# Key blocks of a two-pass attention: low parts formed on GpSimd in the first pass, both parts kept in DRAM

**Profile.** The page is one execution under the profiler, slowest core; times in us unless marked ns, Lnnn a source line. Parts: engine busy times, 40 slices in busy tenths (PEclk is TensorE's granted clock), DMA queues, the critical chain, the costliest instruction groups (busy, mean ns, idle before and its releaser), DMA issues. The chain is left out here.

```text
span 2470.5 us, 33454 instructions
## 1 busy us (share of the span) xinstructions
PE 2346.7 (95%) x13256; PEld 1536.9 (62%) x13256; DVE 1898.3 (77%) x2481; ACT 1011.4 (41%) x1443; POOL 152.1 (6%) x112
## 2 busy tenths in 40 slices
PE   5999999999999899999999999999998999979887
PEld 4666666666666455555555545555555988868676
DVE  4788888888888898888888888888874777562676
ACT  3333333333332455555555555555533234323322
POOL 0000010010010210000000000000012000005100
PEclk9999999999999899999999999999999999989898
DMA  3232322332332332222222322222211000051100
GB/s 130 92 111 103 111 107 94 120 111 90 120 112 81 132 96 85 87 87 86 87 87 80 93 78 87 86 86 87 86 58 34 1 2 1 1 173 70 47 1 18
DMA packets 109564, 198.55 MB, mean 80 GB/s; under 512 B 11872, under 2 KB 24160, under 8 KB 109408
## 3 DMA queue, kind: packets, MB, share of 16 engines
q1 hardware_dynamic: 109408, 196.40, 23.8%
HBM read 119.56 MB, written 76.81 MB: 79 GB/s over the span
## 5 line engine op out<-in xcount | busy, mean ns | idle before, releaser
L305 DVE TENSOR_REDUCE maxima<-sc 128x2 f32<-128x1024 f32 x512 | 603.4, 1221 | 160.7 <-PE sc L372 160.7
L525 DVE TENSOR_TENSOR sums<-sums,probs 128x1024 f32<-128x1024 f32 x496 | 607.7, 1225 | 125.7 <-ACT probs L567 121.2
L567 ACT ACTIVATE probs<-sc 128x1024 f32<-128x1024 f32 x512 | 497.5, 1027 | 417.4 <-PE sc L595 416.6
L607 PE MATMUL po<-probs,v 128*64 128x512 f32 x2048 | 467.5, 598 | 0.0
L592 PE MATMUL sc<-q,k_hi 64*128 64x512 f32 x2048 | 424.1, 411 | 17.1 <-DVE k_lo L492 17.0
L346 PE MATMUL work<-ctxT,wk 128*128 128x512 f32 x1152 | 301.0, 406 | 8.2 <-POOL ctxT L295 8.2
L607 PEld LDWEIGHTS po<-probs,v 128*64 128x64 f32 x2048 | 135.7, 136 | 267.1 <-issue 219.0
L357 PE MATMUL work<-wv,ctxT 128*128 128x512 f32 x1152 | 300.1, 405 | 0.0
L592 PEld LDWEIGHTS sc<-q,k_hi 64*128 64x128 f32 x2048 | 195.1, 188 | 162.8 <-issue 90.1
L346 PEld LDWEIGHTS work<-ctxT,wk 128*128 128x128 f32 x1152 | 207.6, 189 | 94.1 <-issue 46.2
L357 PEld LDWEIGHTS work<-wv,ctxT 128*128 128x128 f32 x1152 | 207.2, 188 | 85.9 <-issue 46.5
(11 more groups left out here) (235 smaller groups left out, 2318.5 us busy)
## 6 DMA issues: line engine op xcount, KB each, us to landing
keys<-k_out SPq DMA_DIRECT2D x128, 256.0 KB, 2.0
values<-v_out SPq DMA_DIRECT2D x32, 1024.0 KB, 4.3
k_raw<-keys SPq DMA_DIRECT2D x128, 256.0 KB, 3.4
v<-values SPq DMA_DIRECT2D x128, 256.0 KB, 2.7
ctx_raw<-in_ctx SPq DMA_DIRECT2D x16, 768.0 KB, 4.8
w_raw<-in_L_attn_w SPq DMA_DIRECT2D x8, 1024.0 KB, 14.0
w_chunk<-in_L_ffn_w_gate SPq DMA_DIRECT2D x16, 176.0 KB, 2.8
quantised_gate<-w_chunk SPq DMA_DIRECT2D x16, 176.0 KB, 2.9
```

The source lines that it names most:

```text
L305: dve.tensor_reduce(t.maxima[:, j, qt, :, g], sc[:, m % 2], AX.X, ALU.max).then_inc(sc_free, 1)
L525: dve.tensor_tensor(s, s, probs[:, i % PS], ALU.add).then_inc(sum_dve, 1)
L567: act.activation(probs[:, i % PS], sc[:, i % SS], ACT.Exp, scale=SCALE).then_inc(p_done, 1)
L607: mm = pe.matmul(po[heads_of(h), :], v[:, pair % VS, kt, heads_of(h)], probs[:, i % PS, h, :], start=(n == 0), stop=(n == PER - 1))
```

**Timings so far.**

| what | before |
|---|---|
| median of 3 runs | 2473.17 us (2473.03 to 2475.51) |
| profiled execution, its own time | 2472.2 us |
| its span | 2470.5 us |
| busy shares of the span | PE 95%, DVE 77%, ACT 41%, POOL 6% |
| 400 to 880 us: busy | PE 469.82, DVE 394.94, ACT 164.89, POOL 53.81 of 480 us; granted clock 0.99; DMA share 0.31, 108 GB/s |
| 1100 to 1500 us: busy | PE 393.52, DVE 341.08, ACT 222.21, POOL 0.00 of 400 us; granted clock 0.99; DMA share 0.28, 86 GB/s |
| first scores of the second phase / last | 819.7 us / 1811.1 us |
| key tile to DRAM / from DRAM, 256 KB each, x128 | 2.0 us / 3.4 us to landing |

**Computes.**

```python
b, n, h, d = 1, 512, 16, 64                       # 8 pairs of heads, G = 8
q = (layernorm(x) @ Wq).reshape(b, n, h, d).transpose(0, 2, 1, 3)
k = (context @ Wk).reshape(b, -1, h, d).transpose(0, 2, 1, 3)    # context: (1, 8192, 384)
v = (context @ Wv).reshape(b, -1, h, d).transpose(0, 2, 1, 3)
sim = jnp.einsum('bhid,bhjd->bhij', q, k) * d ** -0.5
attn = jax.nn.softmax(sim, axis=-1)
out = jnp.einsum('bhij,bhjd->bhid', attn, v).transpose(0, 2, 1, 3).reshape(b, n, h * d)
x = x + out @ Wo + bo
```

**Modification.** The first phase now keeps the rounded key tile in four buffers, GpSimd forms the low part of each key tile (plain minus rounded) in between its context subtractions, and both are stored, each to a DRAM tensor of its own, once the low part is there. The plain tile stays in SBUF, in two buffers. The second phase loads both parts straight into the tiles that TensorE reads, in three buffers each; its rounding on ScalarE and its subtraction on VectorE are gone, as are their semaphores. A key buffer is reloaded once the scores that read it are done.

```diff
@@ -252,12 +252,14 @@
         sb = lambda name, shape, dt=F32: ctx.enter_context(nc.sbuf_tensor(name, shape, dt))
         sem = lambda name: passing(nc, t, name)
         ctxT = sb("ctxT", [P, 2, 2, CT, SB], F32R)
-        k_hi = sb("k_hi1", [P, 3, SB], F32R)
-        k_out = sb("k_out", [P, KEY_SLOTS, SB])
+        k_hi = sb("k_hi1", [P, KEY_SLOTS, SB], F32R)
+        k_lo = sb("k_lo1", [P, KEY_SLOTS, SB], F32R)
+        k_out = sb("k_out", [P, 2, SB])
         v_out = sb("v_out", [P, 2, G, KT, P])
         work = ctx.enter_context(nc.psum_tensor("work", [P, WORK_BANKS, 512], F32))
         sc = ctx.enter_context(nc.psum_tensor("sc1", [P, 2, 2, SB], F32))
         ctx_hi, ctx_lo = sem("ctx_hi"), sem("ctx_lo")
+        k_lo_done = sem("k_lo1_done")
         work_full, work_free, k_hi_done = sem("work_full"), sem("work_free"), sem("k_hi1_done")
         sc_full, sc_free = sem("sc1_full"), sem("sc1_free")
         JOBS = 2 * G
@@ -271,8 +273,9 @@
             for j in range(NSB):
                 for g in range(G):
                     pair = j * G + g
-                    sp.wait_ge(work_free, key_job(j, g) + 1)
-                    sp.dma_start(t.keys[g, j], k_out[:, pair % KEY_SLOTS, :]).then_inc(t.k_stored[pair % KEY_SLOTS], 16)
+                    sp.wait_ge(k_lo_done, pair + 1)
+                    sp.dma_start(t.keys_hi[g, j], f32(k_hi[:, pair % KEY_SLOTS, :])).then_inc(t.k_stored[pair % KEY_SLOTS], 16)
+                    sp.dma_start(t.keys_lo[g, j], f32(k_lo[:, pair % KEY_SLOTS, :])).then_inc(t.k_stored[pair % KEY_SLOTS], 16)
                     if g == 1 and 1 <= j < NSB - 1:
                         sp.wait_ge(ctx_lo, j + 1)
                         sp.dma_start(t.ctx_raw[:, (j + 1) % 2], t.ctx_blocks[j + 1]).then_inc(t.ctx_loaded[(j + 1) % 2], 16)
@@ -283,17 +286,29 @@
                                      v_out[:, j % 2, half * KT:(half + 1) * KT].rearrange("p g k d -> p g (k d)"))\
                           .then_inc(t.v_stored[j % 2][half], 16)
             for b in range(KEY_SLOTS):
-                sp.wait_ge(t.k_stored[b], 16 * (PAIRS // KEY_SLOTS))
+                sp.wait_ge(t.k_stored[b], 32 * (PAIRS // KEY_SLOTS))
             for b in range(2):
                 for half in range(2):
                     sp.wait_ge(t.v_stored[b][half], 16 * (NSB // 2))
 
         @block.gpsimd
         def _(pool):
-            for j in range(NSB):
+            def context_lo(j):
                 pool.wait_ge(ctx_hi, j + 1)
                 pool.tensor_tensor(ctxT[:, j % 2, 1], t.ctx_raw[:, j % 2], f32(ctxT[:, j % 2, 0]), ALU.subtract)\
                     .then_inc(ctx_lo, 1)
+
+            context_lo(0)
+            for j in range(NSB):
+                for g in range(G):
+                    pair = j * G + g
+                    pool.wait_ge(work_free, key_job(j, g) + 1)
+                    if pair >= KEY_SLOTS:
+                        pool.wait_ge(t.k_stored[pair % KEY_SLOTS], 32 * (pair // KEY_SLOTS))
+                    pool.tensor_tensor(k_lo[:, pair % KEY_SLOTS, :], k_out[:, pair % 2, :], f32(k_hi[:, pair % KEY_SLOTS, :]),
+                                       ALU.subtract).then_inc(k_lo_done, 1)
+                    if g == 3 and j + 1 < NSB:
+                        context_lo(j + 1)
 
         @block.vector
         def _(dve):
@@ -317,12 +332,13 @@
                 for g in range(G):
                     pair, w = j * G + g, key_job(j, g)
                     act.wait_ge(work_full, w + 1)
-                    if pair >= 3:
-                        act.wait_ge(sc_full, (pair - 2) * TT)
-                    act.activation(k_hi[:, pair % 3, :], work[:, w % WORK_BANKS, :], ACT.Copy).then_inc(k_hi_done, 1)
                     if pair >= KEY_SLOTS:
-                        act.wait_ge(t.k_stored[pair % KEY_SLOTS], 16 * (pair // KEY_SLOTS))
-                    act.activation(k_out[:, pair % KEY_SLOTS, :], work[:, w % WORK_BANKS, :], ACT.Copy).then_inc(work_free, 1)
+                        act.wait_ge(sc_full, (pair - KEY_SLOTS + 1) * TT)
+                        act.wait_ge(t.k_stored[pair % KEY_SLOTS], 32 * (pair // KEY_SLOTS))
+                    act.activation(k_hi[:, pair % KEY_SLOTS, :], work[:, w % WORK_BANKS, :], ACT.Copy).then_inc(k_hi_done, 1)
+                    if pair >= 2:
+                        act.wait_ge(k_lo_done, pair - 1)
+                    act.activation(k_out[:, pair % 2, :], work[:, w % WORK_BANKS, :], ACT.Copy).then_inc(work_free, 1)
                     half, kt = divmod(g, KT)
                     w = value_job(j, g)
                     act.wait_ge(work_full, w + 1)
@@ -369,7 +385,7 @@
                         pe.wait_ge(sc_free, m - 1)
                     for h in range(2):
                         r = heads_of(h)
-                        mm = pe.matmul(sc[:, m % 2, h, :], t.q[r, 0, g, qt * P:(qt + 1) * P], k_hi[r, pair % 3, :],
+                        mm = pe.matmul(sc[:, m % 2, h, :], t.q[r, 0, g, qt * P:(qt + 1) * P], k_hi[r, pair % KEY_SLOTS, :],
                                        start=True, stop=True)
                     mm.then_inc(sc_full, 1)
 
@@ -390,9 +406,8 @@
         sb = lambda name, shape, dt=F32: ctx.enter_context(nc.sbuf_tensor(name, shape, dt))
         sem = lambda name: t.semaphores.enter_context(nc.semaphore(name))
         KS, VS, PS, SS = 3, 4, 8, 3
-        k_raw = sb("k_raw", [P, KS, SB])
         v = sb("v", [P, VS, KT, P])
-        k_hi, k_lo = sb("k_hi", [P, 2, SB], F32R), sb("k_lo", [P, 2, SB], F32R)
+        k_hi, k_lo = sb("k_hi", [P, KS, SB], F32R), sb("k_lo", [P, KS, SB], F32R)
         probs = sb("probs", [P, PS, 2, N])
         SUMS = 2
         sums = sb("sums", [P, 2, SUMS, 2, N])
@@ -408,7 +423,6 @@
         po = ctx.enter_context(nc.psum_tensor("po", [P, N], F32))
         pl = ctx.enter_context(nc.psum_tensor("pl", [P, N], F32))
         k_in, v_in = ([sem(f"{n}_in{b}") for b in range(s)] for n, s in (("k", KS), ("v", VS)))
-        k_hi_done, k_lo_done = sem("k_hi_done"), sem("k_lo_done")
         columns_zero, columns_done, rows_full, rows_done, pick_done, ones_done = (
             sem(n) for n in ("columns_zero", "columns_done", "rows_full", "rows_done", "pick_done", "ones_done"))
         sc_full, p_done, pv_done = sem("sc_full"), sem("p_done"), sem("pv_done")
@@ -441,8 +455,9 @@
             for n in range(PAIRS):
                 g, j = divmod(n, NSB)
                 if n >= KS:
-                    sp.wait_ge(k_lo_done, n - KS + 1)
-                sp.dma_start(k_raw[:, n % KS], t.keys[g, j]).then_inc(k_in[n % KS], 16)
+                    sp.wait_ge(sc_full, (n - KS + 1) * KT)
+                sp.dma_start(f32(k_hi[:, n % KS]), t.keys_hi[g, j]).then_inc(k_in[n % KS], 16)
+                sp.dma_start(f32(k_lo[:, n % KS]), t.keys_lo[g, j]).then_inc(k_in[n % KS], 16)
                 if n >= VS:
                     sp.wait_ge(pv_done, (n - VS + 1) * KT)
                 sp.dma_start(v[:, n % VS].rearrange("p k d -> p (k d)"), t.values[g, j]).then_inc(v_in[n % VS], 16)
@@ -485,12 +500,6 @@
                 dve.tensor_tensor(pick[:, g, :], t.ident[:, g:g + 1].broadcast_to([P, P]),
                                   t.ident[:, DH + g:DH + g + 1].broadcast_to([P, P]), ALU.add).then_inc(pick_done, 1)
 
-            def keys_lo(n):
-                dve.wait_ge(k_hi_done, n + 1)
-                if n >= 2:
-                    dve.wait_ge(sc_full, (n - 1) * KT)
-                dve.tensor_tensor(k_lo[:, n % 2], k_raw[:, n % KS], f32(k_hi[:, n % 2]), ALU.subtract).then_inc(k_lo_done, 1)
-
             def normalise(g):
                 dve.wait_ge(l_full, g + 1)
                 dve.reciprocal(l_inv[:], pl[:]).then_inc(l_done, 1)
@@ -510,7 +519,6 @@
                 dve.wait_ge(on_hi, g + 1)
                 dve.tensor_tensor(t.onT[:, 1, g, :], on[:], f32(t.onT[:, 0, g, :]), ALU.subtract).then_inc(on_lo, 1)
 
-            keys_lo(0)
             step = 0
             for i in range(TILES):
                 g, n = divmod(i, PER)
@@ -523,8 +531,6 @@
                 else:
                     dve.wait_ge(sum_dve, i - 1)
                     dve.tensor_tensor(s, s, probs[:, i % PS], ALU.add).then_inc(sum_dve, 1)
-                if i % KT == 1 and i // KT + 1 < PAIRS:
-                    keys_lo(i // KT + 1)
                 if g and n == KT - 1:
                     take_outputs(g - 1)
                 if g and n == 8:
@@ -545,17 +551,10 @@
 
         @block.scalar
         def _(act):
-            def keys_hi(n):
-                act.wait_ge(k_in[n % KS], 16 * (n // KS + 1))
-                if n >= 2:
-                    act.wait_ge(sc_full, (n - 1) * KT)
-                act.activation(k_hi[:, n % 2], k_raw[:, n % KS], ACT.Copy).then_inc(k_hi_done, 1)
-
             def outputs_hi(g):
                 act.wait_ge(on_done, g + 1)
                 act.activation(t.onT[:, 0, g, :], on[:], ACT.Copy).then_inc(on_hi, 1)
 
-            keys_hi(0)
             act.wait_ge(rows_full, 1)
```

(8 more changed lines are left out.)

**Forecast.** The prediction took TensorE to bound both attention phases. From 2473.2 us it took 15 us for seven waits and added 1 us for noise, giving 2459 us, range 2455 to 2470 us.

**After the run.**

| | before | after |
|---|---|---|
| median | 2474.12 us (2473.03 to 2475.51, 4 runs) | 2446.73 us (2446.22 to 2447.17, 4 runs) |
| profiled span | 2470.5 us | 2445.4 us |
| busy: PE, DVE, ACT, POOL | 2346.7, 1898.3, 1011.4, 152.1 us | 2339.2, 1817.3, 948.2, 316.6 us |

The account below looks back on a forecast made before the run.

Parts of the forecast that it names:

- seven waits of 2.16 us: Second phase, changes of head pair: TensorE's stand for the subtraction behind the reciprocal goes, 7 x 2.16 = 15 us.
- 1 us of noise: Seam of the two phases: 1 us added to the forecast time for noise.
- TensorE is the bound, and work off its path is free: Both attention phases: TensorE busy 470 of 480 and 394 of 400 us; other engines' work counts only where TensorE stands still.
- TensorE would meet no other wait behind it: Second phase, changes of head pair: next two tiles' scores free to start, the third's exp done at 1215.7 us, before needed.
- The start of the second phase: Before the very first scores: little of the 1.2 us goes, as the row of maxima is ready just before.
- The first phase takes GpSimd's subtractions and the second store: First phase: 128 subtractions of 1.2 us, maxima stay 1.18 us, DMA share up perhaps 0.12 from 0.31; nothing added.
- The rival that put the end at 2497 us: First phase: GpSimd stretches VectorE's maxima, 0.9 us per pair, 0.3 us unabsorbed, times 128; slower by over 0.2%: 0.06.

**Why the prediction was wrong.**

**What set the outcome.** The sum was 2473.2 us less seven waits of 2.16 us (15 us) plus 1 us of noise, 2459 us; measured were 2446.7 us, 27 us faster than before in place of 14. The change removed seven stops of TensorE, one at each change of head pair. Before, TensorE waited there 2.16 us for the low part of a key tile, which stood on VectorE behind a 3.35 us reciprocal. In the profiled execution they cost 15.6 us by themselves and 6.2 us more because the granted clock fell to its lower level (1.2 GHz of 2.4) for some 3 us behind four of the seven. Put back alone on top of the change, with 5 us of VectorE's work, the wait took the kernel from 2447 us to 2470.5 us, against 2473.2 us before the change. Put back alone, 128 subtractions and 128 copies on VectorE and ScalarE (166 us of engine time) gave 2447.7 us.

**TensorE is the bound, and work off its path is free: right.** The run with all the work and none of the wait shows it. Between 830 and 1790 us VectorE was busy 772 of 960 us without that work and 850 with it, and the time moved by at most 1 us. The window from which the prediction took the first phase's load, 470 of 480 us, ran to 880 us and so 60 us into the second phase; in the first phase alone, 60 to 813 us, TensorE was busy 749 of 753 us, so the conclusion holds.

**Seven waits of 2.16 us, 15 us: right.** By the distance of the reciprocals they cost 2.23 us each, 15.6 us in all. That TensorE would meet no other wait behind it was right too: its idle time before the key scores fell from 17.1 to 0.7 us.

**The step that failed: the sum priced a wait at its idle time alone.** The clock read 0.99 in the averages over 400 us and more, and the prediction never asked what the clock did behind each stop. It fell behind four of seven, at 1.54 us each: 6.2 us, the largest missing term, and gone with the stops. With the wait put back alone it fell again behind four of seven; with the wait lengthened to 3.66 us, behind all seven. This could be read before: the distance between reciprocals is 124.16 us at some head pairs and 125.70 us at others, with the same idle time of 2.16 us.

**Smaller terms, missing or of the wrong sign.** The start of the second phase was called worth little and gave 2.1 us, since the second pair's low part was also waited for (0.68 us) and the first scores ran at the lower clock for 5.0 us in place of 6.0 us. 1 us was added as noise at the seam of the phases, and it didn't come. The first phase ended 0.9 us earlier, which is scatter. With 0.3 us behind the last reciprocal these terms make up the 25.1 us between the two profiled spans; the 2.3 us by which the medians lie further apart have no cause shown. The medians of the kernel before itself differ by 1 us between the two sets of runs (2474.1 and 2473.2 us). Single executions of it spread over 4.4 us in 13, those of the kernel after over 1.0 us in 4: a number of drops that changes from one execution to the next would do that, but only one execution of each kernel was profiled. The range, 2455 to 2470 us, allowed only 4 us beyond the sum and held no term for the clock.

**The first phase takes GpSimd's subtractions and the second store: right.** A subtraction took 1.29 us for an estimate of 1.2; VectorE's maxima stayed at 1221 ns; the DMA share rose from 0.29 to 0.41 over 60 to 813 us, and from 0.28 to 0.40 in the second phase, without a wait. The rival that put the end at 2497 us, GpSimd stretching the maxima, didn't happen.

**What to carry to other kernels.**

Where one engine bounds a stage, look for the few places at which it stops, not for the work that can be taken from its neighbours: here 166 us of neighbours' work were worth at most 1 us, and seven stops of 2 us were worth 22 us. A long operation in another engine's queue, such as a reciprocal of 3.35 us, is a stop for whatever stands behind it and is waited for; but moving it can make new waits at its new place: here it left 9.9 us of an expected 21.8 us. Price a stop of TensorE as its idle time and the low clock behind it: compare the period with and without the stop, and the granted clock in windows of a few microseconds, since a clock of 0.99 over the stage hid 6 us.

**What the runs showed of the hardware.**

The granted clock fell behind idle times of TensorE the more often the longer they were. Behind idle times of 0.74 to 0.76 us, two for each of seven head pairs, it never fell; behind 2.16 us it fell 4 times of 7, behind 2.21 us 4 times of 7 and at partly other places; behind 3.66 us it fell 7 times of 7. A drop cost 1.54 us after the waits of about 2.2 us, and 1.3 to 2.6 us after those of 3.66 us. Which of the waits of 2.2 us were followed by a drop differed between the two kernels; what decides it was not tested, and each count is from one profiled execution. (The Trainium skill, "TensorE: Matmul & The Clock Gate", section "What's actually happening", says that TensorE's clock stands at one of two levels, 1.2 or 2.4 GHz, by how busy it was of late. The trace agrees: score matmuls start in pairs 0.43 us apart behind a drop and 0.23 us apart elsewhere, and the granted clock at the start of the second phase was 0.50, then 1.00.)
